# Recurrence stage of a vision tower: gate on VectorE, input normalisation on ScalarE, state zeroed by GpSimd, one tile projected for the class row

### What is the reference?

```python
h = h + recurrence(_layernorm(h))

def recurrence(x, W_k, W_v, W_q):
    k, v, q = (einsum('tbd,nd->tbn', x, W).reshape(T, B, 32, 8) for W in (W_k, W_v, W_q))
    def step(S, kvq):
        k_t, v_t, q_t = kvq
        k_norm = k_t / (norm(k_t, axis=-1) + 1e-6)
        delta = v_t - einsum('bnij,bnj->bni', S, k_norm)
        S_new = tanh(S + einsum('bni,bnj->bnij', delta, k_norm))
        Sq = einsum('bnij,bnj->bni', S_new, q_t)
        return S_new, Sq * silu(Sq)
    return scan(step, zeros, (k, v, q))[1]
```

### What was edited?

The gated output (`gate`) moves from GpSimd to VectorE and its "+1" moves from a ScalarE pass into the VectorE operation. The normalisation of the input moves from VectorE to ScalarE, as scale and bias, for which GpSimd's `root` computes a shift in two more steps. GpSimd zeroes the state instead of VectorE, and zeroes the rows for the experts later. The class row's input is projected for one tile instead of two.

```diff
@@ -382,10 +382,13 @@
         ident = m.sb("ident", [P, P])
         mhalf = m.sb("mhalf", [P, 2])
         eps = m.sb("eps", [P, 2])
+        minus_one = m.sb("minus_one", [P, 2])
         half = m.sb("half", [P, U])
         stats = m.sb("stats", [P, 2, 6])
         mv = m.sb("mv", [P, 2, 2])
         rstd = m.sb("rstd", [P, 2])
+        minus = m.sb("minus", [P, 2])
+        shift = m.sb("shift", [P, 2])
         xn = m.sb("xn", [P, 2, D])
         xT = m.sb("xT", [P, 2, 2 * P])
         kvq = [m.sb(f"kvq{b}", [P, 3, U, BW]) for b in range(2)]
@@ -437,7 +440,6 @@
         q_product = [m.sem(f"q_product{g}") for g in range(2)]
         sk_done = [m.sem(f"sk_done{g}") for g in range(2)]
         sq_done = [m.sem(f"sq_done{g}") for g in range(2)]
-        th_done = [m.sem(f"th_done{g}") for g in range(2)]
         gate_done = [m.sem(f"gate_done{g}") for g in range(2)]
         out_done = m.sem("out_done")
         ocls_out = m.sem("ocls_out")
@@ -458,6 +460,12 @@
             for n in range(2 * pairs + 1, NB + 1):
                 turn(n, n % 2)
 
+        def tiles_of(k):
+
+            if isinstance(k, int) and k == 0:
+                return lambda s: H[:, CLS + s, :]
+            return lambda s: H[:, bass.ds(2 * k - 2 + s, 1), :]
+
         block = stack.enter_context(nc.Block())
 
         @block.sync
@@ -467,7 +475,7 @@
             sp.wait_ge(row_copied, 1)
             sp.dma_start(row_dram.unsqueeze(0), row[:, :]).then_inc(row_out, 16)
             sp.wait_ge(row_out, 16)
-            sp.wait_ge(consts, 6)
+            sp.wait_ge(consts, 7)
             for b in range(2):
                 sp.dma_start(kvq[b][0:NBLK, :, U - 1, :],
                              row_dram.rearrange("(c b j) -> b c j", c=3, j=BW)).then_inc(row_in, 16)
@@ -488,59 +496,49 @@
 
         @block.gpsimd
         def _(pool):
-            pool.sem_inc(out_done, 2)
             nc.gpsimd.memset(mhalf[:, :], -0.5).then_inc(consts, 1)
             nc.gpsimd.memset(eps[:, :], EPS).then_inc(consts, 1)
+            nc.gpsimd.memset(minus_one[:, :], -1.0).then_inc(consts, 1)
             nc.gpsimd.memset(half[:, :], 0.5).then_inc(consts, 1)
             nc.gpsimd.memset(ident[:, :], 0.0).then_inc(consts, 1)
             for b in range(2):
                 nc.gpsimd.memset(kvq[b][:, :, U - 1, :], 0.0).then_inc(consts, 1)
-            pool.wait_ge(consts, 6)
+            pool.wait_ge(consts, 7)
             nc.gpsimd.affine_select(out=ident[:, :], in_=ident[:, :], compare_op=ALU.not_equal, fill=1.0,
                                     base=0, pattern=[[-1, P]], channel_multiplier=1).then_inc(ident_done, 1)
-            nc.gpsimd.memset(zero_rows[:, :], 0.0).then_inc(zero_ready, 1)
-            rstd_steps = Steps(pool, m.sem("pool_rstd"), 1)
+            nc.gpsimd.memset(S[:, :, :, :], 0.0).then_inc(state_zero, 1)
+            rstd_steps = Steps(pool, m.sem("pool_rstd"), 3)
             norm_steps = Steps(pool, m.sem("pool_norm"), 1)
-            out_steps = Steps(pool, m.sem("pool_out"), 2)
 
             def root(k):
 
                 rstd_steps.round(k)
                 pool.wait_ge(var_done, k + 1)
+                if not isinstance(k, int) or k > 0:
+                    pool.wait_ge(xn_done, k)
                 rstd_steps.then_wait(nc.gpsimd.tensor_tensor(rstd[:, :], mv[:, :, 1], eps[:, :], ALU.add))
-                nc.gpsimd.tensor_tensor(rstd[:, :], rstd[:, :], mhalf[:, :], ALU.pow).then_inc(rstd_done, 1)
+                rstd_steps.then_wait(nc.gpsimd.tensor_tensor(rstd[:, :], rstd[:, :], mhalf[:, :], ALU.pow))
+                rstd_steps.then_wait(nc.gpsimd.tensor_tensor(minus[:, :], mv[:, :, 0], minus_one[:, :], ALU.mult))
+                nc.gpsimd.tensor_tensor(shift[:, :], minus[:, :], rstd[:, :], ALU.mult).then_inc(rstd_done, 1)
 
             def norm(n):
 
                 pool.wait_ge(ss_done, n + 1)
                 norm_steps.round(n)
                 norm_steps.then_wait(nc.gpsimd.tensor_tensor(nrm[:, :], ss[:, :], half[:, :], ALU.pow),
-                                     (consts, 6))
+                                     (consts, 7))
                 nc.gpsimd.tensor_scalar(nrm[:, :], nrm[:, :], 1e-6, None, ALU.add).then_inc(nrm_done, 1)
-
-            def gate(n, b):
-
-                out_steps.round(n)
-                for g in range(2):
-                    pool.wait_ge(gate_done[g], n + 1)
-                out_steps.then_wait(nc.gpsimd.tensor_tensor(o[:, :, :], th[b][:, :, :], sq[b][:, :, :], ALU.mult))
-                tiles = H[:, bass.ds(2 * n, 2), :]
-                out_steps.then_wait(nc.gpsimd.tensor_tensor(
-                    tiles, tiles, o[:, 0:U - 1, :].rearrange("p (s u) j -> p s (u j)", s=2), ALU.add))
-                nc.gpsimd.tensor_copy(ocls[:, bass.ds(n, 1), :], o[0:NBLK, U - 1:U, :]).then_inc(out_done, 1)
-                pool.wait_ge(out_done, n + 3)
 
             def turn(n, b):
                 if exists(n + 3, NB):
                     root(n + 3)
                 if exists(n + 1):
                     norm(n + 1)
-                if exists(n - 1):
-                    gate(n - 1, 1 - b)
 
             root(0)
             root(1)
             root(2)
+            nc.gpsimd.memset(zero_rows[:, :], 0.0).then_inc(zero_ready, 1)
             norm(0)
             all_turns(pool, turn)
             pool.wait_ge(ocls_in, 16)
@@ -569,7 +567,7 @@
                     for c in range(2):
                         last = nc.tensor.matmul(ps_kvq[:, t, j, :], xT[:, c, t * P:(t + 1) * P],
                                                 w[:, c, j * D:(j + 1) * D], start=c == 0, stop=c == 1)
-                if t == 1:
+                if t == 1 or (isinstance(k, int) and k == 0):
                     last.then_inc(kvq_done, 1)
 
             def add_up(out, product, g, done):
@@ -605,11 +603,21 @@
             for k in range(3):
                 turn_x(k)
                 project(k, 0)
-                project(k, 1)
+                if k > 0:
+                    project(k, 1)
             all_turns(pe, turn)
 
         @block.scalar
         def _(act):
+            def normalise(k, tiles):
+                act.wait_ge(rstd_done, k + 1)
+                if not isinstance(k, int) or k > 0:
+                    act.wait_ge(xT_done, k)
+                for s in range(2):
+                    last = nc.scalar.activation(xn[:, s, :], tiles(s), ACT.Identity, scale=rstd[:, s:s + 1],
+                                                bias=shift[:, s:s + 1])
+                last.then_inc(xn_done, 1)
+
             def copy_xT(k):
                 act.wait_ge(xT_done, k + 1)
                 nc.scalar.activation(xT[:, :, :], ps_xT[:, :, :], ACT.Copy).then_inc(xT_copied, 1)
@@ -636,12 +644,12 @@
                 sums = ps_sq[g][:, 0:(hi - lo) * BW].rearrange("p (u j) -> p u j", j=BW)
                 act.wait_ge(sq_done[g], n + 1)
                 act.wait_ge(out_done, n + 1)
-                nc.scalar.activation(th[b][:, lo:hi], sums, ACT.Tanh, scale=0.5).then_inc(th_done[g], 1)
-                nc.scalar.activation(sq[b][:, lo:hi], sums, ACT.Square, scale=0.5 ** 0.5)
-                act.wait_ge(th_done[g], n + 1)
-                nc.scalar.activation(th[b][:, lo:hi], th[b][:, lo:hi], ACT.Copy, bias=1.0).then_inc(gate_done[g], 1)
+                nc.scalar.activation(th[b][:, lo:hi], sums, ACT.Tanh, scale=0.5)
+                nc.scalar.activation(sq[b][:, lo:hi], sums, ACT.Square, scale=0.5 ** 0.5).then_inc(gate_done[g], 1)
 
             def turn(n, b):
+                if exists(n + 3, NB):
+                    normalise(n + 3, tiles_of(n + 3))
                 if exists(n + 1):
                     if not isinstance(n, int) or n > 0:
                         act.wait_ge(q_product[1], n)
@@ -657,13 +665,16 @@
                     if exists(n - 1):
                         read_out(n - 1, 1 - b, g)
 
+            normalise(0, tiles_of(0))
             copy_xT(0)
+            normalise(1, tiles_of(1))
             act.wait_ge(kvq_done, 1)
             nc.scalar.activation(row[:, :].rearrange("p (c d) -> p c d", c=3), ps_kvq[0:1, 0, :, :],
                                  ACT.Copy).then_inc(row_copied, 1)
             act.wait_ge(row_copied, 1)
             act.sem_inc(kvq_copied, 1)
             copy_xT(1)
+            normalise(2, tiles_of(2))
             copy_kvq(1, 0)
             copy_xT(2)
             all_turns(act, turn)
@@ -672,6 +683,8 @@
         def _(dve):
             stat_steps = Steps(dve, m.sem("dve_stat"), 1)
             cls_squared = m.sem("dve_cls_squared")
+            out_steps = Steps(dve, m.sem("dve_out"), 1)
+            dve.sem_inc(out_done, 2)
             kn_steps = Steps(dve, m.sem("dve_kn"), 2)
             change_steps = [Steps(dve, m.sem(f"dve_change{g}"), 2) for g in range(2)]
 
@@ -680,19 +693,10 @@
                 stat_steps.round(k)
                 for s in range(2):
                     last = nc.vector.bn_stats(stats[:, s, :], tiles(s))
```

(38 more changed lines are left out.)

### What does the profiler show before the change?

How to read it: one execution, slowest core, us unless ns; L and a number is a source line. 1 busy time by engine, 2 the same in 40 slices (tenths; PEclk the granted TensorE clock), 3 DMA queues, 4 the chain that set the end, 5 groups by cost and what they waited for, 6 DMA issues and landing times. The chain is left out here.

```text
span 2744.4 us, 36745 instructions
## 1 busy us (share of the span) xinstructions
PE 2314.5 (84%) x12085; PEld 1790.2 (65%) x12102; DVE 1686.2 (61%) x3415; ACT 872.9 (32%) x1646; POOL 845.5 (31%) x1048
## 2 busy tenths in 40 slices
PE   7967888876669999999999999869799999755655
PEld 4645777765558888888888888757556656433333
DVE  4866999994535555555555555769344444378887
ACT  1112333333213333332322233211244444344444
POOL 2446999962450000000000000745433333012221
PEclk9988999995789999999999999979699999978897
DMA  2113000001142333233454452310000000100000
GB/s 62 54 35 154 0 0 0 0 0 41 58 156 100 135 127 119 100 135 127 170 192 181 159 187 99 96 41 0 2 3 1 1 1 1 51 8 13 14 13 14
DMA packets 58722, 181.80 MB, mean 66 GB/s; under 512 B 9038, under 2 KB 45967, under 8 KB 52128
## 3 DMA queue, kind: packets, MB, share of 16 engines
q1 hardware_dynamic: 41504, 153.61, 15.4%
q0 software_dynamic: 6272, 16.85, 1.9%
q10 hardware_dynamic: 10880, 10.49, 1.1%
HBM read 147.02 MB, written 33.64 MB: 66 GB/s over the span
## 5 line engine op out<-in xcount | busy, mean ns | idle before, releaser
L1223 PE MATMUL ex_ps_up<-ex_xT,ex_wt 128*128 128x256 f32 x2560 | 573.0, 380 | 10.1 <-DMA ex_b<-experts_b_dram 10.1
L1223 PEld LDWEIGHTS ex_ps_up<-ex_xT,ex_wt 128*128 128x128 f32 x2560 | 481.4, 190 | 82.0 <-issue 17.4
L1195 POOL DMA_INDIRECT ex_routed<-ys_dram,place x66 | 65.9, 999 | 937.8 <-DMA ys_dram<-ex_yrow 918.0
L1311 DVE SCALAR_TENSOR_TENSOR ex_gl<-ex_ps_up,ex_wt,ex_x 128x256 f32<-128x256 f32 x320 | 140.1, 480 | 261.2 <-ACT ex_x L1264 261.2
L1223 PE MATMUL ex_ps_up<-ex_xT,shared_w 128*128 128x256 f32 x1088 | 247.0, 384 | 3.6 <-DVE ex_glc L1315 2.9
L1223 PEld LDWEIGHTS ex_ps_up<-ex_xT,shared_w 128*128 128x128 f32 x1088 | 208.4, 193 | 33.5 <-issue 4.0
L1264 ACT ACTIVATE ex_x<-ex_ps_up,ex_wt 128x256 f32<-128x256 f32 x320 | 134.4, 471 | 272.8 <-PE ex_ps_up L1223 272.8
L1269 ACT ACTIVATE ex_th<-ex_glc 128x256 f32<-128x256 f32 x228 | 94.9, 416 | 360.9 <-DVE ex_glc L1315 360.9
L1998 DVE TENSOR_REDUCE at_mx<-at_ps_s 128x2 f32<-128x516 f32 x128 | 88.8, 694 | 184.6 <-PE at_ps_s L1838 184.6
L579 PE MATMUL rec_ps_sk<-rec_T,rec_ident 128*128 128x256 f32 (+1 forms) x512 | 138.6, 432 | 67.9 <-DVE rec_T L716 67.8
L517 POOL TENSOR_TENSOR rec_nrm<-rec_ss,rec_half 128x65 f32<-128x65 f32 x16 | 172.6, 10784 | 17.9 <-DVE rec_ss L700 17.9
(11 more groups left out here) (294 smaller groups left out, 4406.1 us busy)
## 6 DMA issues: line engine op xcount, KB each, us to landing
ex_wt<-experts_dram SPq DMA_DIRECT2D x40, 2568.0 KB, 9.5
xs_dram<-rec_zero_rows SPq DMA_DIRECT2D x10, 1024.0 KB, 12.2
ex_xrow<-xs_dram SPq DMA_DIRECT2D x40, 256.0 KB, 3.0
ys_dram<-ex_yrow ACTq DMA_DIRECT2D x40, 256.0 KB, 3.0
ex_b<-experts_b_dram SPq DMA_DIRECT2D x41, 128.0 KB, 3.1
tok_xa<-tok_x_dram SPq DMA_DIRECT2D x16, 260.0 KB
tok_xr<-tok_xr_dram SPq DMA_DIRECT2D x16, 256.0 KB, 2.7
out_dram<-ff_res SPq DMA_DIRECT2D x32, 128.0 KB, 1.7
```

The lines of the kernel that those rows point to most:

```text
L1223: last = nc.tensor.matmul(ps_up[h % 2][:, w, k, :], w13[t.w][:, c, w, k, h * P:(h + 1) * P], xT[t.b][:, c, :], start=c == 0, stop=c == 1)
L1311: last = nc.vector.scalar_tensor_tensor(gl[:, k, :], ps_up[h % 2][:, 0, k, :], b13[t.w][:, h, 0, k:k + 1], x3[:, k, :], ALU.add, ALU.mult)
```

### What were the times without the change?

| what | value |
|---|---|
| median of 3 runs | 2749.01 us (2744.8 to 2749.65) |
| the profiled execution's own time | 2746.14 us |
| span of the profiled execution | 2744.4 us |
| mean granted TensorE clock | 0.925 of full speed |
| recurrence, about | 186 us to 615 us of the span |
| one turn in the middle of it | 24.59 us (the same VectorE product starts at 352.86 and 377.45 us) |
| busy in 330 to 400 us (70 us) | VectorE 66.34, GpSimd 63.90, TensorE 61.68, ScalarE 23.17 us |

### Did it help?

Slower: a run takes 1.7% more time than it did.

| what | before | after |
|---|---|---|
| median | 2748.99 us (2744.8 to 2749.65, 4 runs) | 2793.92 us (2791.3 to 2797.07, 4 runs) |
| ratio of after to before | | 1.0167, 95% interval 1.015 to 1.0185 |
| span of the profiled execution | 2744.4 us | 2789.5 us |
| the recurrence, from its first DMA to the next stage's first memset | 186.19 to 630.79: 444.60 us | 185.59 to 675.32: 489.73 us |
| a turn in the middle (one start of VectorE's second S*k product to the next) | 24.59 us | 28.37 us |

What follows compares the result with a forecast made beforehand. VectorE was taken to bound the recurrence, with a new wait for ScalarE's copy; 2749 + 47 for the turns - 6 for the start and end = 2790 us, 8 times in 10 between 2771 and 2803; slower 0.86.

Steps and rivals of the forecast that it cites:

- VectorE sets the pace of a turn: Recurrence, 16 turns of about 24.6 us: VectorE, 95% busy, bounds each; GpSimd's long power runs beside its work.
- The copy had no slack: ScalarE's copy of k, v, q in a turn: ends at 379.63, only 0.10 us before VectorE's second T product.
- the root's first two steps would be held by the two products: GpSimd's root: first step ends with the Tq product, second with the T product at 379.8 to 380.4.
- The wait of VectorE for the copy: Each turn: after the late root, ScalarE normalises 0.7 us and copies 2.07 us; VectorE stands some 3.7 us.
- What leaves and what comes to VectorE: VectorE's turn: normalisation 1.05 us and about 0.85 us of T product leave, 1.65 us comes; alone -0.25 us.
- the gate's move by itself: VectorE's turn: two gate passes, tiny copy and waits add 1.65 us; first T product without GpSimd's gate saves about 0.85.
- 47 us over 14 turns: Recurrence: net about +3.4 us a turn for 14 turns, +47 us.
- The start, -3.7 us: Start of the recurrence: half of the 7.80 us class-row projection goes, -3.7 us; moving GpSimd's zeroing gives little.
- The end, -2.5 us: End of the recurrence: shorter gate after the last turn gives about 1.5 us, two turns without normalisation 1 us.
- The rival forecast: Turns: root steps slip between VectorE's products, copy keeps its place, 0.25 us a turn gained; about 2739 us; faster 0.11.

### Why was the prediction right?

The main cause: the changed kernel is 44.9 us slower (2748.99 to 2793.92 us) because in each of 14 turns VectorE stands about 4.4 us for ScalarE's copy of k, v and q, 61 us in all; some 12 us of them are won back in the same turns, where VectorE has less to do and other waits are shorter, and 4.3 us at the start and the end of the stage. The copy stands in ScalarE's program behind the normalisation of a later input, and that waits for a scale and shift which the four short steps of GpSimd's root deliver late, as each of the first two has to wait for the end of the VectorE product beside it. With ScalarE's copy put ahead of its normalisation, and nothing else changed, the kernel took 2749.21 us; with the moments and GpSimd's root made a turn earlier, and ScalarE's order kept, 2739.34 us.

- **VectorE sets the pace of a turn.** Right. The turn grew from 24.59 to 28.37 us, and the 3.78 us are the new wait (4.41 us), less 0.63 us that VectorE is better off elsewhere in the turn.
- **The copy had no slack (it ended 0.10 us before VectorE's product), and the root's first two steps would be held by the two products.** Right, and to the order of the steps: the first, an addition, and the second, a power, took 2.13 and 2.65 us, and 0.19 and 0.70 us where VectorE had no product to run. The power ended 0.58 us after the product, inside the 0.07 to 0.67 us that was forecast.
- **The wait of VectorE for the copy, forecast at 3.7 us.** Mis-sized: it measured 4.41 us. From the end of VectorE's product, the scale and shift were there after 1.13 us, ScalarE began 0.22 us later, its two normalising passes held it 1.00 us where 0.7 was reckoned (each 128x256 pass with scale and shift has a mean of 593 ns), and the copy took 2.06 us with its hand-over.
- **What leaves and what comes to VectorE, -0.25 us a turn.** Also mis-sized, the other way: -0.63 us, of which the parts explain 0.58. The normalisation gave back 1.00 us (from VectorE's sum of squares to its reciprocal 14.35 us before, 13.35 us after), where 1.05 was forecast. The gate took 1.54 us where 1.65 was reckoned, and GpSimd's leaving the first S*k product was worth 1.12 us where 0.85 was: 0.87 us of the product (3.21 to 2.34 us) and 0.25 us of idle time ahead of it. So the gate's move by itself, forecast at +0.80 us a turn, came to +0.42 by these parts. The errors in the wait and in this sum partly cancel, and that is luck: +3.78 us a turn where +3.4 was forecast.
- **47 us over 14 turns.** 49.47 us measured, though not every turn costs the same. The first costs 1.80 us (27.15 us where it was 25.35): VectorE stands 4.50 us for the copy there too, but in the kernel before it stood 1.94 us at that point for TensorE's sums, and that wait is gone.
- **The start, -3.7 us.** -3.49 us measured, 3.31 of it from the class row's projection, 4.49 us where it was 7.80 (less than half of it went, and half would have been 3.9, not the 3.7 of the forecast); GpSimd's zeroing of the state indeed held the first root, to 190.01 us, though its moments were done at 186.99.
- **The end, -2.5 us (the last gate and two turns without normalisation).** Too much: the first of those turns gave nothing (23.53 us against 23.51) and all behind it 0.87 us. In that turn VectorE gains 0.72 us from its subtraction to the second S*k product, and pays 0.74 us ahead of the subtraction, 0.66 of it a new wait for TensorE's sums.
- **The rival forecast, that GpSimd's short steps slip in between VectorE's products and the kernel gets faster (2739 us).** It did not come about with this order. It is real when they are placed elsewhere: with the moments and the root a turn earlier the kernel took 2739.34 us and is 0.3% faster than before (0.9959 to 0.9982).

With the normalisation back on VectorE, the gate moved and the start changed, the kernel took 2744.63 us, within 0.2% of before (0.9982 to 1.0002). With the gate back on GpSimd and the normalisation on ScalarE it took 2794.66 us. The loss belongs to the normalisation's place in ScalarE's order together with the lateness of its scale, as either of them put right takes it away. The gate on VectorE costs about 0.3 us a turn where the normalisation is on VectorE (24.86 us against 24.59), which the shorter start pays for, and no time that shows where it is on ScalarE.

### What carries over to other kernels?

Before work is moved to an idle engine, ask where in that engine's program order it lands, and whether its input is there by then; ScalarE was 32% busy and still became the one that everything waited for, as a late step in front of an urgent one makes the urgent one late. Short GpSimd steps that have to be back soon should be placed beside VectorE's short or single-input operations, not beside its long products of two tensors: the same four steps took 5.41 us in one place and 2.07 us in the other. When a wait is taken away, look for where its causes go next: with the copy first, the root's steps pushed GpSimd's long power behind the start of a VectorE product in 9 of 16 turns, and VectorE stood 1.6 us for it there where it had stood 0.3.

### What did the runs show of the hardware?

A short GpSimd step that starts beside a VectorE product of two SBUF tensors lasts until the product has ended: 0.19 us became 2.13 us, ending 0.05 us after the product, and a power of two columns of 0.70 us became 2.65 us, ending 0.58 us after it. It goes both ways; VectorE's first S*k product took 3.21 us on average with GpSimd's gate beside it and 2.34 us without. The Trainium skill, SBUF — State Buffer, section "SBUF: two separate sides", has VectorE and GpSimd share one pair of ports as an exclusive lock, which a VectorE operation with two SBUF inputs takes against a GpSimd operation that reads SBUF, and which whoever starts first keeps; the traces agree for these short steps, which began 0.21 us behind the products that held them.

They do not agree with the same section's "gets the pair for the whole instruction". GpSimd's long power of 128x65 elements took 10.78 us, and where it began first the VectorE products beside it did not wait for its end: they kept their lengths. In the changed kernel (timeline):

```profile
373.20 10.79 POOL L528 TENSOR_TENSOR rec_nrm<-rec_ss,rec_half 128x65 f32<-128x65 f32 x1 [4.05 <-DVE rec_ss L704]
...
373.49 2.36 DVE L732 TENSOR_TENSOR rec_T<-rec_delta,rec_kn 128x2112 f32<-128x2112 f32 x1
375.88 2.36 DVE L734 TENSOR_TENSOR rec_S<-rec_S,rec_T 128x2112 f32<-128x2112 f32 x1
```

The power began 0.29 us ahead of the product here and neither was held. With ScalarE's copy put ahead of its normalisation, one trace has both cases (timelines of two turns):

```profile
328.78 10.78 POOL L528 TENSOR_TENSOR rec_nrm<-rec_ss,rec_half 128x65 f32<-128x65 f32 x1
329.40 2.36 DVE L732 TENSOR_TENSOR rec_T<-rec_delta,rec_kn 128x2112 f32<-128x2112 f32 x1
...
353.62 2.36 DVE L732 TENSOR_TENSOR rec_T<-rec_delta,rec_kn 128x2112 f32<-128x2112 f32 x1
353.63 12.99 POOL L528 TENSOR_TENSOR rec_nrm<-rec_ss,rec_half 128x65 f32<-128x65 f32 x1
```

In the nine turns of that kernel in which the power began 0.01 to 0.09 us behind the start of the product, it took 12.91 to 12.99 us; in the other seven it took 10.78 to 10.80 us. This fits a power that needs the ports for its reads at the beginning and not while it computes. That is a reading of the two cases; no run took the reads and the computing apart.
